# Constants on ScalarE's queue, transposes between the K and V projections, statistics later in the step

**Profile.** How to read it: one execution, slowest core, us unless ns; L and a number is a source line. 1 busy time by engine, 2 the same in 40 slices (tenths; PEclk the granted TensorE clock), 3 DMA queues, 4 the chain that set the end, 5 groups by cost and what they waited for, 6 DMA issues and landing times.

```text
span 2186.2 us, 28517 instructions; the slowest of 8 cores (2180.0 to 2186.2 us)
## 1 busy us (share of the span) xinstructions
PE 2094.7 (96%) x10525; PEld 993.6 (45%) x10736; DVE 819.0 (37%) x1305; ACT 288.6 (13%) x434; POOL 263.4 (12%) x476
## 2 busy tenths in 40 slices
PE   2789999999999999999999999999999989999999
PEld 0444545445455444444444444444444434444444
DVE  2555334334345441121322124422312592344432
ACT  0223112112022111111111111111111000000000
POOL 0222233233332000000000000000000000000000
PEclk9999999999999999999999999999999999999999
DMA  7535204222743445444444444444444573656572
GB/s 174 136 106 108 49 11 68 49 42 37 125 78 97 136 116 107 77 76 70 76 73 74 77 77 70 76 77 70 76 77 70 151 213 100 211 170 213 164 220 79
DMA packets 62485, 222.67 MB, mean 102 GB/s; under 512 B 7568, under 2 KB 8080, under 8 KB 58256
## 3 DMA queue, kind: packets, MB, share of 16 engines
q0 software_dynamic: 27648, 100.68, 28.3%
q1 hardware_dynamic: 25488, 103.39, 15.0%
q10 hardware_dynamic: 9216, 16.78, 3.0%
HBM read 304.70 MB, written 16.78 MB: 147 GB/s over the span
## 4 chain that ended last, share of the span: by engine, by line
PE 93%; DMA 2%; DVE 2%; issue 2%; ACT 1%; SPq 0%; DVEq 0%; ACTq 0%
PE pP L507 29%; PE pl L698 20%; PE pg L689 20%; PE p L705 19%; DMA H128s<-H 1%; PE pX L516 1%; PE pg L677 1%; PE pg L676 1%; PE pA L574 1%; ACT xlna L760 1%; DMA w2land<-w_t 1%; SPq L380 0%; DVE mom L872 0%; PE pg L653 0%; PE pl L659 0%
## 5 line engine op out<-in xcount | busy, mean ns | idle before, releaser
L689 PE MATMUL pg<-xln,wb 128*128 128x512 bf16 x1976 | 443.0, 379 | 2.1
L698 PE MATMUL pl<-xln,wb 128*128 128x512 bf16 x1976 | 443.0, 379 | 2.1
L705 PE MATMUL p<-wb,hid 128*128 128x512 bf16 x1819 | 404.0, 381 | 11.8 <-DVE xln L1072 5.6
L1083 DVE TENSOR_TENSOR htmp<-gsil,pl 128x1024 bf16<-128x1024 bf16 x64 | 78.2, 1222 | 655.7 <-PE pl L698 643.7
L689 PEld LDWEIGHTS pg<-xln,wb 128*128 128x128 bf16 x2016 | 197.3, 98 | 237.9
L698 PEld LDWEIGHTS pl<-xln,wb 128*128 128x128 bf16 x2016 | 197.3, 98 | 237.8
L705 PEld LDWEIGHTS p<-wb,hid 128*128 128x128 bf16 x1856 | 181.6, 98 | 233.0 <-issue 18.0
L849 ACT ACTIVATE gsil<-pg 128x1024 bf16<-128x1024 f32 x64 | 65.6, 1024 | 771.1 <-PE pg L689 771.1
L1071 DVE TENSOR_TENSOR wb<-w2land 128x512 bf16<-128x512 f32 x128 | 88.6, 692 | 180.8 <-PE p L705 160.3
L1053 DVE TENSOR_TENSOR hid<-hid 128x1024 bf16<-128x1024 bf16 x160 | 110.5, 691 | 9.7 <-ACT hid L841 0.2
L1054 DVE TENSOR_TENSOR hid<-hid 128x1024 bf16<-128x1024 bf16 x160 | 109.9, 687 | 0.0
(11 more groups left out here) (108 smaller groups left out, 1816.0 us busy)
## 6 DMA issues: line engine op xcount, KB each, us to landing
wb<-w_t POOLq DMA_DIRECT2D x128, 512.0 KB, 6.2
w2land<-w_t SPq DMA_DIRECT2D x128, 512.0 KB, 4.2
xland<-xa SPq DMA_DIRECT2D x8, 1024.0 KB, 12.5
xland<-x SPq DMA_DIRECT2D x8, 1024.0 KB, 6.0
xs<-x SPq DMA_DIRECT2D x8, 1024.0 KB, 8.8
xp_s<-xs SPq DMA_DIRECT2D x8, 1024.0 KB, 5.9
xlna<-wo_t POOLq DMA_DIRECT2D x8, 512.0 KB, 17.0
xln<-xp_s ACTq DMA_DIRECT2D x16, 256.0 KB, 16.4
```

The lines of the kernel that those rows point to most:

```text
L689: mm = e.matmul(pg[par][:, HALF[half]], wb1[par][:, k * 128:(k + 1) * 128], xln[:, col(k, half)], start=(k == 0), stop=(k == 15))
L698: mm = e.matmul(pl[par][:, HALF[half]], wb3[par][:, k * 128:(k + 1) * 128], xln[:, col(k, half)], start=(k == 0), stop=(k == 15))
L705: return e.matmul(p8[tc][:, :], hid[:, hs:hs + 128], w2_tile(mblk, d, p), start=(at == 0), stop=(at == 63))
L1083: e.tensor_mul(htmp[par][:, :], gsil[par][:, :], pl[par][:, :]).then_inc(s("gated"), 1)
```

**Old kernel.**

| What | us |
|---|---|
| Time, median of 3 runs | 2186.68 |
| The profiled execution's own time | 2187.87 |
| Its span, slowest core (all: 2180.0 to 2186.2) | 2186.2 |
| TensorE busy over the span | 2094.7 (96%) |
| First transposes start; K projection of step 0; V projection of step 0 | 41.53; 44.83; 51.17 |
| K projection of step 1 starts; of the first own step | 57.63; 130.21 |
| Issue of the first K and V weight blocks (eight DMAs) | 1.6 to 5.3 |
| Aggregate, Ln, Exp of one block of rows | 0.27, 0.29, 0.20 |
| K projection (15 matmuls in the trace): after the gap that ends at 67.76; in the other steps 1 to 7 | 5.08; 3.40 |

**Computes.**

```python
def reference(x, Wq, Wk, Wv, Wo, rms_w, W1, W2, W3):       # x: (4, 2048, 2048) fp32
    # layer 1: attention on the normalized x
    n = layernorm(x)                                       # rows of 2048
    q, k, v = (n @ Wq, n @ Wk, n @ Wv)                     # 16 heads of 128
    q, k = rotary(q), rotary(k)
    for chunk in chunks_of_128_tokens:                     # decayed linear attention, per head
        out = (q * q_decay) @ kv + ((q @ k.T) * dmask) @ v
        kv = r_C * kv + (k * k_decay).T @ v
    x = x + (rms_norm(out) * rms_w) @ Wo
    # layer 2: gated FFN with a Hadamard transform of the hidden 8192 columns
    n = layernorm(x)
    h = fwht(silu(n @ W1.T) * (n @ W3.T)) / sqrt(8192)
    return x + h @ W2.T
```

**Patch.** The nine constants are issued on ScalarE's queue as the first thing of its program, and no longer on SyncE's queue; the first mask tables are loaded behind the eighth block of x. In the first eight steps the transposes of rows p+1 stand between the K and the V projection, no longer behind V. VectorE measures rows p+2 at the end of step p, directly before it normalizes them, no longer at its beginning. ScalarE's order in a step is the same as before: root of rows p+2, then the copy of rows p+1.

```diff
@@ sync_program
-        load_x(0)
-        load_x(1)
-        for dst, src in ((idents, id_h), (cosp, cosp_h), (sinp, sinp_h), (kds, kd_h), (r128s, r128_h),
-                         (cosm, cosm_h), (sinm, sinm_h), (rmsc, rmsc_h), (H128s, H128_h)):
-            e.dma_start(out=dst[:, :], in_=src.ap()).then_inc(s("consts_landed"), 16)
-        load_tables(0)
-        for n in range(2, 16):
+        for n in range(16):
             load_x(n)
+            if n == 7:
+                load_tables(0)
@@ tensor_program
                 if p:
                     add_to_state(g, p - 1)
+                if g == 0:
+                    turn_normed("ln1", p + 1, xn[(p + 1) % 2])
                 if p == 0:
                     e.wait_ge(s("wv_landed"), 64 * (g + 1))
                 project(ahead(g, p, 1), lambda k: xlna[:, of_chunk(k, p)], WV[g])
                 if g and p == 0:
                     score(8 * g - 1)
-                if g == 0:
-                    turn_normed("ln1", p + 1, xn[(p + 1) % 2])
@@ scalar_program
+        for dst, src in ((idents, id_h), (cosp, cosp_h), (sinp, sinp_h), (kds, kd_h), (r128s, r128_h),
+                         (cosm, cosm_h), (sinm, sinm_h), (rmsc, rmsc_h), (H128s, H128_h)):
+            e.dma_start(out=dst[:, :], in_=src.ap()).then_inc(s("consts_landed"), 16)
         e.wait_ge(s("eps_set"), 1)
         root("ln1", 0)
@@ vector_program
             for p in range(8):
-                if g == 0:
-                    measure_x(p + 2)
                 rotary_products(turn_ahead(g, p), ahead(g, p, 0), cosp, sinp, p)
...
                 if g and p == 0:
                     mask(8 * g - 1)
                 if g == 0:
+                    measure_x(p + 2)
                     norm_x(p + 2)
```

**Estimate beforehand.** The prediction took TensorE to bound the first eight steps, apart from 2.16 us idle a step awaiting ScalarE's copy. Before 2186.7, chain +34, clock +13, start -4 were summed to about 2231 us, range 2219 to 2242.

**Effect.** New time over old: 1.0277, so slower.

The changed kernel takes 2246.83 us (median of 4 runs, 2246.18 to 2248.41) against 2186.47 us for the kernel before on the same chip: a ratio of 1.0277, 95% interval 1.0259 to 1.0294, so slower by 2.8% or 60 us. The spans of the profiled executions are 2245.1 us (core 6) and 2186.2 us (core 0). The first K projection of the own steps starts at 188.14 us after and at 130.21 us before: 57.9 of the 58.9 us between the spans arise before it, in the stretch that was changed. In some executions, of the kernel before too, the cores of one die are granted a lower clock and the time is several per cent longer; ratios and their intervals leave such executions out.

A forecast was written before the change was run, and what follows sets the result against it.

The forecast's parts named there:

- A step grows by 4.9 us from the chain: First eight steps: from V's end, late statistics, root and copy leave TensorE 7.0 us idle; step 15.0 us, 34 us over seven.
- The clock costs about 1.9 us in each of eight gaps: K projections behind the longer idle gaps: lower granted TensorE clock, about 1.9 us each, 13 us less the one already paid.
- The start gains 3 to 5 us: Before step 0: constants stop holding the first transposes until 41 us, V starts near 40 instead of 51 us; 3 to 5 us left.
- The other side: First eight steps: copy not behind late statistics, steps about 8 us, kernel near 2160 us; no separate chance, within 2% had 0.43.

**Why the steps came out as predicted and the time did not.**

The main cause of the measured 60 us: the statistics of rows p+2 moved behind the V projection of step p, and ScalarE, which works in order, takes the root of rows p+2 before it copies the transposed rows p+1. So the copy for the next K projection waits for the statistics. TensorE stands idle for about 6.5 us in front of each of eight K projections (2.16 us before), and is then granted half its clock. With that one move alone, nothing else changed, the kernel took 2234.09 us (one run) against 2189.35 us; with all changes but ScalarE's copy put ahead of the root, 2197.92 us in place of 2246.83 us. The other two moves made the rest: the constants' move a start 6 us later, and the transposes' move, alone a gain of some 9 us, lengthened the steps here, because behind V they would have fallen into the gap: steps 1 to 7 took 120.3 us with all changes and 112.9 us with the late statistics alone.

- **A step grows by 4.9 us from the chain (seven steps, 34 us): right.** With the gap filled by 28 further matmuls, which leaves the chain as it is and takes the clock out, a step took 14.72 us against 10.13 us before, 4.6 us more, or 32 us in seven steps; the step had been forecast at 15.0 us. The terms were durations from the trace of before (scaling 0.69, statistics 2.46, copy 1.94 us); they were the same in the trace after (0.69, 2.46, 1.92).
- **The clock costs about 1.9 us in each of eight gaps (13 us net): right in mechanism, mis-sized.** Filling the gap shortened the step from 17.05 to 14.72 us, so the clock cost 2.33 us a gap, or 18.6 us in eight; of this 1.7 us had been paid before, which leaves 17 us. The span agrees: 2245.1 us without and 2227.1 us with the filling, 18.0 us. The size had been taken from a K projection behind a gap of 2.16 us, whose rows give 1.7 us (5.08 in place of 3.40 us) and not 1.9; behind 6.5 us of idleness it took 5.94 us, against 3.6 us with the gap filled.
- **The start gains 3 to 5 us: wrong, and this is the step that failed.** The prediction took the constants to be out of the way early and the V weights to land when they had landed before. But the first K projection started 6.1 us later, at 50.97 us in place of 44.83 us, and V of step 0 at 57.97 us, not near 40 us. Before, the third and fourth block of x, 2 MB, stood on SyncE's queue behind the constants. Without the constants there they were issued at the same 20 us but moved from about 24 us on, and shared the DMA engines with constants and weights: between 20 and 30 us they took 31.1% of the engines, and the packets of the constants and of the weights fell from 436 each to 304 each. All nine constants are waited for as one, so the last decides: 47.66 us in place of 41.53 us. The last V weights, too, took 42.3 us to land in place of 35.1 us. With the constants' move alone the kernel took 2192.84 us, 1.0025 of before; with the same move and these two blocks of x held back until the constants had landed, 2186.1 us, 0.9995 of before, and TensorE began at 40.62 us. With x held, going first on a queue of their own gained the constants about 1 us of start against the kernel before, which the kernel's time does not show; what their move let loose cost 7 us.
- **The other side: the copy does not end up behind the statistics, and the kernel reaches about 2160 us.** It did end up there. With all changes but the copy put ahead of the root it does not, and even so a step took 10.64 us and the kernel 2197.92 us, for the late statistics also hold up the normalization and so the next transposes (2.45 us of idle TensorE a step). With the transposes moved alone, the statistics at their old place, the copy is free as well, and the kernel took 2179.64 us, 0.9961 of before: steps fell to 8.0 to 9.0 us, near the 8 us of that case, except where a block of x landed late (5.24 us of VectorE's waiting, passed on as 5.03 us to TensorE). Neither came near 2160 us.

Together: by the K projections, 47.7 us in steps 1 to 7, 4.1 us in step 0, 6.1 us at the start, 1.0 us behind, in all 58.9 us between the spans. The forecast of 2231 us (2219 to 2242) was 16 us low: the start accounts for some 14 us of it (K of step 1 was expected about 4 us earlier and came 10.2 us later, at 67.84 in place of 57.63 us), the clock for 4 us, and the chain for 2 us the other way. (The forecast's terms as written, 2186.7 + 34 + 13 - 4, make 2229.7 us and not 2231.) The range was too narrow for a start whose order of transfers had not been read.

The Trainium skill says in "TensorE: Matmul & The Clock Gate", section "HAM oscillation — how this bites in real kernels", of a kernel whose wait for its next data was long enough and came back in every round, that every round's matmuls began on a cold clock. The trace agrees: 0.50 granted at the start of all eight K projections behind gaps of about 6.5 us, 1.00 once the gap was filled. The 2.16 us wait of the kernel before came back in every step too, and only one K projection behind it was granted 0.50. It also says in "DMA: Bandwidth & Descriptors", section "Issuing engines are not separate DMA queues", that transfers issued by different engines run on the same 16 DMA engines and interleave. The trace agrees: on a queue of their own the last of the nine constants landed later, not earlier, once loads of x ran beside it.

What stays open: what the changed kernel would take if TensorE waited for the identity matrix alone in place of all nine constants was not run. The identity had landed by 8.9 us (issued at 1.06, 7.8 us to land), but the last V weights, issued at 5.3 us, only at about 47.6 us; from these times an estimate puts V of step 0 there and not at 40 us.

**What to carry to other kernels.**

When a producer is moved later, read the program of every in-order engine between it and its consumer: what stands behind the wait is moved too, even where it needs nothing of it, as ScalarE's copy did here. When a transfer is taken out of a queue, ask what stood behind it and now starts, because that will share the engines with the transfer you meant to hurry. And price an idle gap of TensorE as its length plus the clock behind it; here 4.6 us of chain came with 2.3 us of clock, while the old gap of 2.16 us had cost clock in one step of eight.

**What the runs showed of the hardware that was not expected.**

Queues that had packets waiting advanced packet for packet, not byte for byte: from 20 to 30 us the weights moved 304 packets and 1.10 MB, the constants 304 packets and 0.10 MB. Once the blocks of x moved as well, from about 24 us on, it held for all three; the changed kernel from 26 to 28 us (queue, kind: packets, MB, share of 16 engines; q1 carries x, q0 the weights, q10 the constants):

```profile
q1 hardware_dynamic: 45, 0.37, 56.6%
q0 software_dynamic: 40, 0.14, 40.5%
q10 hardware_dynamic: 42, 0.03, 4.7%
```

In the same 2 us the kernel before moved 87 packets of weights and 87 of constants. So here a list of small transfers took as long as its number of packets: the constants, 0.61 MB in 1296 packets, landed with the last of 4.19 MB of weights in 1152. And more work on TensorE made the kernel faster: 28 matmuls more in each of eight steps, 18.0 us less span.
